# A four-layer graph network on one core: the column half of the diffusion goes into the second search

## The chip, the cores and the metric

One core of a Trainium2 chip runs the whole program in one launch. The metric is the device time in microseconds (us). The engines are TensorE (PE; its weight loads are PEld), VectorE (DVE), ScalarE (ACT), GpSimd (POOL) and SyncE (SP), which only issues DMAs here. Each runs its own instructions in order and they meet by semaphores.

## The reference

x is 1354 x 256 and adj 1354 x 1354, sparse, with weights on its diagonal. Each of four layers adds a term to x, computed from h = relu(layernorm(x)). Layer 0 is `(1-t) * support + t * (adj @ support)`. Layer 2 is an attention with 8 heads and layer 3 a gated pair of graph products. The change lies in layer 1 and the end of layer 0. Layer 1:

```python
S = S + eye
Rf = S / S.sum(axis=1, keepdims=True)   # rows
Rb = S / S.sum(axis=0)[:, None]         # columns
for s in range(2):
    A = nucleus_softmax(Xa)    # keep the largest weights of each row up to 0.9 of its mass
    Xf, Xb, Xa = Rf @ Xf, Rb @ Xb, A @ Xa
    Z = Z + Xf @ U1[s] + Xb @ U2[s] + Xa @ U3[s]
Y = h + Z                      # then a layernorm with gamma and beta
```

## The kernel before, in words

The 1354 rows are cut into T = 11 tiles of up to 128. `rows_b` holds adj and later the softmax weights by rows, `adjT` the transposed adjacency, and `hT` the transposed h or S h. Everything in this stage is fp32 but the logits, which are products of fp16 halves.

**End of layer 0.** SyncE stores the transposed adjacency to HBM in three column chunks (2.56, 2.56 and 1.65 MB and their tails) and then the bias of layer 2, a tile at a time, from a ring of two in `bias_ring`. GpSimd makes each bias tile with two instructions (L473, L476) and waits before the third tile for the first store. Behind the last tile it makes v = x + beta (L481), which SyncE spills to HBM. VectorE finishes x and its layernorm (L1151, L1157), adds the identity to the diagonal of `adjT` (L1213), and then takes the low halves of the projections (`take_low`, L1229). The logits need those. The PE program waits for the diagonal (`s_s_ready`) ahead of `logits(0)`.

**Layer 1, one step.** `project_qk` makes the projections, and ScalarE copies them out (L884). `logits` (L606) makes a tile in 6 matmuls, VectorE takes its maximum (L1237) and ScalarE its exponential (L893). Then comes the search for each row's cut: `halve` is run 7 times in the first step and 10 in the second. Each halving scans every tile (L1266), adding up what lies above a candidate (L1251), and does some small instructions (L1283 to L1287). In the first step VectorE scans all 11 tiles. In the second it scans 7, and ScalarE the other 4 in two passes each (L915), in a hardware loop. `threshold` and one more scan end the search; two flags are reduced over the 128 partitions by GpSimd (`any_row`, L464), and VectorE branches on them. `attention` then masks, transposes and multiplies tile by tile.

**The diffusion.** Beside logits(0) TensorE makes the first of six groups of S h (L650), one product behind each tile, and then the other five. For U1 and then for U2 it makes, in a tile's bank, hT times both steps' weights, 512 columns (L537). ScalarE takes the first half as a part of y into a ring of four (`part`, L933), and the second half, scaled by the row or column sums, into v (L955). Then 11 products of S with v follow (L531, 22 half-matmuls each), of which each is again a part. GpSimd adds all parts to y, 44 in the first step (L490). `any_row(0)` is queued behind these on GpSimd. The PSUM banks 6 and 7 take turns for all of it, and a bank is free when its take is done (`step_freed`). hT lies in `slot_t`, which is used again for the transposed Xa after the first attention step. SyncE reads the bias back when step `DIFFUSED` is made, then y, then Wk.

## Time and profile before

| | |
|---|---|
| Median of 3 runs (lowest, highest) | 1866.24 us (1860.56, 1868.79) |
| The profiled execution | 1866.5 us, span 1864.7 us |
| PE busy, DVE busy, ACT busy, POOL busy | 81%, 65%, 42%, 11% of the span |
| First search, without and with its threshold | 171.1 to 316.3, to 380.5 us |
| Second search, without and with its threshold | 524.6 to 654.8, to 718.3 us |
| Mean granted clock of TensorE | 0.901 |

All times in the text are counted from the start of the span. A row of a timeline has start, length, engine, line, operation, and, in brackets, how long the engine was idle before and what ended that. A table of stages has, behind the stretch and its length, the busy us and the number of instructions (x) of PE, PEld, DVE, ACT and POOL, then TensorE's granted clock as a share of full, the DMA engines' busy share and GB/s. A group of lines has its busy us and the mean ns of one. The clock is 1.00 at 2.4 GHz and 0.50 at 1.2 GHz.

### The profile page before, as it was taken

The page shows a single profiled execution, that of the slowest core. Times are in us where ns is not written, and L with a number is a line of the kernel's source. Part 1 is how long each engine was busy: PE and PEld are TensorE (multiplying, and loading weights), DVE is VectorE, ACT ScalarE, POOL GpSimd, SP SyncE. Part 2 cuts the span into 40 slices and gives each one's busy share as a digit, 9 for nine tenths or more (in the row PEclk, how much of TensorE's full clock was granted, in tenths as well). Part 3 has the DMA queues.
Part 4 walks back from the last instruction along what each step waited for, and adds up shares of the span by engine and source line. Part 5 has one row for each costly group of instructions (what it writes and reads, how often), then busy time and mean ns, then how long its engine had stood idle before and what let it go on. Part 6 is the DMA issues. An engine that isn't in the chain of part 4 may idle for free.

```text
span 1864.7 us, 24981 instructions
## 1 busy us (share of the span) xinstructions
PE 1506.7 (81%) x10081; PEld 1145.7 (61%) x10081; DVE 1203.7 (65%) x1998; ACT 787.2 (42%) x1191; POOL 210.6 (11%) x157
## 2 busy tenths in 40 slices
PE   5969999579800003768999999999999999998998
PEld 5833586467200002657686777868687786966787
DVE  3377999942479998985646556464655646466481
ACT  4724202064488803555434344343444444344220
POOL 3690425100100000330000000000000000000001
PEclk8989999789755555978999999999999999999999
DMA  8312000300100000110543525163452525378000
GB/s 314 122 77 70 1 0 1 152 6 30 46 0 0 0 0 0 46 51 1 103 70 70 102 34 113 31 110 58 84 89 49 103 36 104 53 159 184 1 4 27
DMA packets 269379, 116.69 MB, mean 63 GB/s; under 512 B 248614, under 2 KB 260376, under 8 KB 268500
## 3 DMA queue, kind: packets, MB, share of 16 engines
q1 hardware_dynamic: 269268, 115.14, 26.7%
q8 instruction: 79, 1.29, 0.3%
q14 instruction: 32, 0.26, 0.0%
HBM read 36.39 MB, written 17.44 MB: 29 GB/s over the span
## 4 chain that ended last, share of the span: by engine, by line
PE 71%; issue 16%; DVE 8%; ACT 3%; DMA 1%; POOL 0%; SPq 0%; DVEq 0%; POOLq 0%; ACTq 0%
PE psum L694 27%; PE psum L760 17%; PE psum L531 14%; PE psum L537 5%; PE psum L632 3%; PE psum L650 3%; DVE slot_u L1383 2%; DMA slot_b<-in_adj 1%; DVE slot_b L1398 1%; DVE slot_k L1385 1%; PE psum L640 1%; PE psum L606 1%; DVE slot_a L1213 1%; DVE small L1146 0%; DVE slot_r L1512 0%
## 5 line engine op out<-in xcount | busy, mean ns | idle before, releaser
L760 PE MATMUL psum<-slot_h,slot_p 128*128 128x256 f16 (+2 forms) x2904 | 330.5, 272 | 0.6 <-DVE slot_x L1521 0.6
L694 PE MATMUL psum<-slot_k,slot_v 128*128 128x512 f16 (+2 forms) x1584 | 318.0, 355 | 12.7 <-DVE slot_b L1512 6.9
L760 PEld LDWEIGHTS psum<-slot_h,slot_p 128*128 128x128 f16 (+2 forms) x2904 | 286.1, 99 | 35.2 <-DVE slot_x L1521 0.9
L640 PE MATMUL psum<-ident,slot_b 128*128 128x128 f32 (+3 forms) x242 | 37.4, 315 | 270.5 <-DVE slot_b L1398 270.5
L694 PEld LDWEIGHTS psum<-slot_k,slot_v 128*128 128x128 f16 (+1 forms) x1584 | 156.8, 99 | 156.3 <-DVE slot_b L1512 8.2
L1266 DVE SCALAR_TENSOR_TENSOR slot_p<-slot_b,small 128x1354 f32<-128x1354 f32 (+1 forms) x147 | 242.2, 1713 | 1.8 <-DVE small L1251 1.6
L1074 ACT ACTIVATE psum<-psum,small 128x1354 f32<-128x1354 f32 (+1 forms) x88 | 119.9, 1362 | 271.5 <-DVE small L1497 271.5
L640 PEld LDWEIGHTS psum<-ident,slot_b 128*128 128x128 f32 (+3 forms) x242 | 32.3, 165 | 275.9 <-DVE slot_b L1398 274.7
L694 PE MATMUL psum<-slot_t,slot_b 128*128 128x170 f16 x2304 | 175.6, 237 | 2.5 <-DVE slot_t L1464 2.5
L694 PEld LDWEIGHTS psum<-slot_t,slot_b 128*128 128x128 f16 x2304 | 173.1, 97 | 3.2 <-DVE slot_t L1464 2.8
L1493 DVE CUSTOM_DVE_ANT_0 psum<-psum,slot_a 128x1354 f32<-128x1354 f32 (+1 forms) x88 | 138.2, 1571 | 37.1 <-PE psum L694 37.1
L531 PE MATMUL psum<-slot_v,slot_a 128*128 128x256 f32 (+3 forms) x726 | 157.6, 379 | 1.8 <-ACT slot_v L955 1.8
L531 PEld LDWEIGHTS psum<-slot_v,slot_a 128*128 128x128 f32 (+3 forms) x726 | 134.6, 186 | 25.4 <-ACT slot_v L955 3.6
L508 POOL TENSOR_TENSOR slot_x<-slot_x,slot_p 128x256 f32<-128x256 f32 (+1 forms) x11 | 8.0, 725 | 1018.5 <-ACT slot_p L1131 1018.5
L915 ACT ACTIVATE psum<-slot_b,small 128x1354 f32<-128x1354 f32 (+1 forms) x80 | 110.0, 1375 | 16.0 <-DVEq L1261 16.0
L490 POOL TENSOR_TENSOR slot_x<-slot_x,slot_r 128x256 f32<-128x256 f32 (+1 forms) x55 | 67.2, 1226 | 255.0 <-ACT slot_r L933 255.0
L1512 DVE TENSOR_TENSOR slot_r<-psum,slot_r 128x1354 f16<-128x1354 f32 (+1 forms) x44 | 69.0, 1569 | 40.4 <-ACT slot_r L1083 40.4
L1512 DVE TENSOR_TENSOR slot_b<-psum,slot_b 128x1354 f16<-128x1354 f32 (+1 forms) x44 | 69.0, 1569 | 39.9 <-ACT slot_b L1083 39.9
L933 ACT ACTIVATE slot_r<-psum,small 128x256 f32<-128x256 f32 (+1 forms) x55 | 26.1, 474 | 128.8 <-PE psum L531 95.8
L1504 DVE RECIPROCAL small<-small 128x1 f32<-128x1 f32 (+1 forms) x88 | 14.3, 163 | 91.4 <-ACT psum L1074 91.4
L1014 ACT ACTIVATE slot_k<-slot_b,small 128x1354 f16<-128x1354 f32 (+1 forms) x22 | 31.1, 1414 | 99.6 <-DVEq L1369 93.0
L1479 DVE SCALAR_TENSOR_TENSOR slot_v<-psum,slot_v 128x340 f16<-128x340 f32 x64 | 32.8, 512 | 46.1 <-ACT slot_v L1063 46.1
(201 smaller groups left out, 2251.2 us busy)
## 6 DMA issues: line engine op xcount, KB each, us to landing
bias<-slot_u SPq DMA_DIRECT2D x10, 677.0 KB, 3.3
slot_a<-bias SPq DMA_DIRECT2D x1, 6770.0 KB
slot_b<-adj_transposed SPq DMA_DIRECT2D x10, 677.0 KB, 4.9
slot_b<-in_adj SPq DMA_DIRECT2D x2, 2708.0 KB, 15.5
adj_transposed<-slot_a SPq DMA_DIRECT2D x2, 2560.0 KB
slot_w<-in_L_gnn_Wout SPq DMA_DIRECT2D x8, 256.0 KB, 3.1
adj_transposed<-slot_a SPq DMA_DIRECT2D x1, 1650.0 KB
slot_u<-in_L_gnn_U SPq DMA_DIRECT2D x6, 256.0 KB, 4.3
```

The source lines that it names most:

```text
L490: nc.gpsimd.tensor_tensor(y[0:ROWS[t], t, :], (y if stage else h)[0:ROWS[t], t, :], rings[0:ROWS[t], n % 4, :], ALU.add).then_inc(s_y_add, 1)
L531: last = nc.tensor.matmul(dst, lhs[0:ROWS[k], k, t * P:t * P + ROWS[t]], rhs[0:ROWS[k], k, :], start=(k == 0), stop=(k == T - 1))
L537: last = nc.tensor.matmul(dst, lhs[:, kd, t * P:t * P + ROWS[t]], w[:, kd, :], start=(kd == 0), stop=(kd == KD - 1))
L632: last = nc.tensor.matmul(dst, pT[0:ROWS[k], t % 2, k, 0:ROWS[t]], rhs[0:ROWS[k], k, :], start=(k == 0), stop=(k == T - 1))
L640: last = nc.tensor.transpose(bank(3 * (t % 2) + b)[0:ROWS[k], i * P:i * P + ROWS[t]], rows_b[0:ROWS[t], t, k * P:k * P + ROWS[k]], ident[0 ...
L694: last = nc.tensor.matmul(dst, lhs(pl), rhs(pr), start=(first and n == 0 and m == 0), stop=(final and n == len(pieces) - 1 and m == len(PA ...
L760: last = nc.tensor.matmul(dst, pT2[n % 2][0:ROWS[k], part, k, 0:ROWS[i]], vw[0:ROWS[k], other, k, :], start=(part == HI and k == 0 and oth ...
L915: nc.scalar.activation(psum[0:r, 3 * m * BANK:3 * m * BANK + N], rows_b[0:r, t, :], func, bias=cand[0:r, t:t + 1], scale=-1.0, accum_out=s ...
L1074: nc.scalar.activation(logits_of(n, r), logits_of(n, r), ACT.Exp, bias=neg_top[0:r, t:t + 1], scale=2.0, accum_out=total[0:r, t:t + 1]).th ...
L1266: nc.vector.scalar_tensor_tensor(out=(junk, junk_a)[t % 2][0:r, :], in0=rows_b[0:r, t, :], scalar=cand[0:r, t:t + 1], in1=rows_b[0:r, t, : ...
L1493: nc.vector.tensor_tensor_reduce(out=logits_of(n, r), in0=logits_of(n, r), in1=bias[0:r, t, :], scale=1.0, scalar=-3.0e38, op0=ALU.add, op ...
L1512: nc.vector.tensor_tensor(att16[n % 2][0:r, LO, 0:N], logits_of(n, r), att16[n % 2][0:r, HI, 0:N], ALU.subtract).then_inc(s_att_lo, 1)
```

## The change

1. The stores take turns: bias tiles 0 and 1, chunk 0 of the transposed adjacency, tiles 2 and 3, chunk 1, tile 4, chunk 2, and the rest of the tiles.
2. All six groups of S h are made behind logits(0). The wait for the diagonal moves behind the logits.
3. `diffuse` replaces the two rounds. hT times the second step's weights (256 columns) gives v. Then one bank accumulates hT times the first step's weights and S times v, 13 matmuls a tile (26 half-matmuls). The row half (U1) runs in the first search: ScalarE writes the scaled sum straight to y, and GpSimd adds h, 11 additions. The column half (U2) runs in the second search.
4. ScalarE's share of the second search is written out instead of looped, and `take_cols` stands between its passes: behind each second pair of passes two takes, until the 11 tiles of v2 are taken, then one (a `part`, which GpSimd adds), until 11 of these are taken.
5. `any_row` runs on TensorE: two transposes into one row of PSUM, and VectorE takes the maxima from there.
6. hT stays in `slot_t` through the second search. The transposed Xa goes to `slot_h` (`xaT`), and so does v2 after it. SyncE's loads of Wk, y and bias wait until the column half is made (`COLS_DONE`). `equal_sums[0]` moves to `slot_r`.

```diff
+            for b, tiles in enumerate((range(0, 2), range(2, 4), range(4, 5))):
+                store_bias(tiles)
+                store_adjT(b)
+            store_bias(range(5, T))
...
-            sp.wait_ge(s_step, DIFFUSED)
+            sp.wait_ge(s_x_out, 32)
+            sp.wait_ge(s_step, COLS_DONE)
+            for u in range(2):
+                sp.dma_start(stage_in[u], Wk[u * P:(u + 1) * P, :]).then_inc(s_stage[u], 16)
+            sp.dma_start(h[:, 0:TL, :], rows_of(y_dram, 0, TL)).then_inc(s_x_back, 16)
+            sp.dma_start(h[0:RL, TL, :], y_dram[TL * P:N, :]).then_inc(s_x_back, 16)
             sp.dma_start(bias[:, 0:TL, :], rows_of(bias_dram, 0, TL)).then_inc(s_adj_again, 16)
...
-                pool.wait_ge(s_flags, s + 1)
-                nc.gpsimd.partition_all_reduce(flags_all, flags, P, bass.bass_isa.ReduceOp.max).then_inc(s_flags_all, 1)
...
+            for t in range(T):
+                pool.wait_ge(s_step_taken, 6 + T + t + 1)
+                nc.gpsimd.tensor_tensor(y[0:ROWS[t], t, :], y[0:ROWS[t], t, :], h[0:ROWS[t], t, :],
+                                        ALU.add).then_inc(s_y_add, 1)
             n = 0
-            for stage in range(6):
+            for stage in range(3):
...
+            def any_row(s):
+
+                pe.wait_ge(s_flags, s + 1)
+                for part in range(2):
+                    last = nc.tensor.transpose(bank(0)[0:1, part * P:(part + 1) * P], flags[:, part:part + 1], ident[:, :])
+                last.then_inc(s_flags_tr, 1)
+
+            def diffuse(u, w):
+
+                for t in range(T):
+                    step_done(times_hT(bank(step_bank(), D, ROWS[t]), u[:, :, 1, :], t))
+                pe.wait_ge(*step_freed(steps_made[0] - 1))
+                for t in range(T):
+                    dst = bank(step_bank(), D, ROWS[t])
+                    for kd in range(KD):
+                        nc.tensor.matmul(dst, hT[:, kd, t * P:t * P + ROWS[t]], u[:, kd, 0, :], start=(kd == 0), stop=False)
+                    for k in range(T):
+                        last = nc.tensor.matmul(dst, adjT[0:ROWS[k], k, t * P:t * P + ROWS[t]], w[0:ROWS[k], k, :],
+                                                start=False, stop=(k == T - 1))
                     step_done(last)
 
-            project_qk(0)
+            project_qk(0, hT)
+            logits(0)
             pe.wait_ge(s_s_ready, 1)
-            logits(0, first_group)
...
+            diffuse(u1, v)
+            any_row(0)
             attention_step(0, h)
...
+            project_qk(1, xaT)
             logits(1)
+            diffuse(u2, v2)
+            any_row(1)
             attention_step(1, v)
...
+            def take_cols(n):
+
+                product, t = divmod(n, T)
+                r = ROWS[t]
+                b = next_step()
+                if product:
+                    part(bank(b, D, r), col_inv[0:r, t:t + 1], r)
+                else:
+                    nc.scalar.activation(v2[0:r, t, :], bank(b, D, r), ACT.Copy,
+                                         scale=col_inv[0:r, t:t + 1]).then_inc(s_step_taken, 1)
+
+            cols_taken = 0
+            for i in range(FAST[1]):
+                act.wait_ge(s_cand, i + 1)
+                for n in range(T - MINE[1]):
+                    for m in range(2):
+                        share_pass(i, n, m)
+                    if n % 2:
+                        due = min(2 * (cols_taken // 2 + 1), T) if cols_taken < T else cols_taken + 1
+                        for n_col in range(cols_taken, min(due, 2 * T)):
+                            take_cols(n_col)
+                        cols_taken = min(due, 2 * T)
...
-                dve.wait_ge(s_flags_all, s + 1)
-                link(nc.vector.tensor_copy(flags_int, flags_all))
+                dve.wait_ge(s_flags_tr, s + 1)
+                link(nc.vector.reduce_max(flags_all[0:1, :], bank(0, 2 * P, 1).rearrange("p (f n) -> p f n", f=2), AX_X))
+                link(nc.vector.tensor_copy(flags_int[0:1, :], flags_all[0:1, :]))
```

## Rows read from the trace of the kernel before

**Rows 1.** The page's part 4, the chain of the whole span by engine.
```profile
PE 71%; issue 16%; DVE 8%; ACT 3%; DMA 1%; POOL 0%; SPq 0%; DVEq 0%; POOLq 0%; ACTq 0%
```

**Rows 2.** Table of stages: length, busy us of each engine, clock, DMA share.
```profile
171.10:316.30 145.20, 142.82 (x508) 94.31 (x507) 140.66 (x182) 27.94 (x64) 56.32 (x36) 1.00 0.00 1
316.30:380.50 64.20, 35.34 (x164) 29.73 (x162) 59.33 (x84) 3.78 (x8) 8.81 (x9) 0.79 0.29 115
524.60:654.80 130.20, 0.00 (x0) 0.00 (x0) 119.34 (x199) 113.64 (x160) 0.00 (x0) 0.50 0.00 0
```

**Rows 3.** The chain around 300 us, and ScalarE's timeline at 209 us.
```profile
299.10 52.55 PE psum L531 x242
...
208.79 0.48 ACT L933 ACTIVATE slot_r<-psum,small 128x256 f32<-128x256 f32 x1 [2.16 <-PE psum L537]
209.16 0.47 ACT L955 ACTIVATE slot_v<-psum,small 128x256 f32<-128x256 f32 x1
```

**Rows 4.** Timelines of GpSimd at 377 us and of TensorE at 40 us.
```profile
377.73 0.37 POOL L464 PARTITION_ALL_REDUCE small<-small  x1 [24.78 <-DVE small L1357]
...
40.43 0.41 PE L561 MATMUL psum<-ident,slot_k 128*64 128x128 f32 x2 [0.53 <-ACT slot_a L845]
```

**Rows 5.** Timelines of VectorE and ScalarE, end of a second-search step.
```profile
575.26 0.16 DVE L1276 SCALAR_TENSOR_TENSOR small<-small 128x4 f32<-128x4 f32 x1 [0.39 <-ACT psum L915]
...
576.94 1.39 ACT L915 ACTIVATE psum<-slot_b,small 128x1354 f32<-128x1354 f32 x1 [1.71 <-DVEq L1261]
```

**Rows 6.** VectorE's groups of lines, first search, then second search.
```profile
L1266 DVE SCALAR_TENSOR_TENSOR slot_p<-slot_b,small 128x1354 f32<-128x1354 f32 (+1 forms) x77 | 132.9, 1791 | 0.2
...
L1283 DVE TENSOR_TENSOR small<-small 128x11 f32<-128x11 f32 x7 | 2.8, 401 | 0.2
...
L1266 DVE SCALAR_TENSOR_TENSOR slot_p<-slot_b,small 128x1354 f32<-128x1354 f32 x70 | 109.3, 1626 | 1.6 <-DVE small L1251 1.6
...
L1283 DVE TENSOR_TENSOR small<-small 128x11 f32<-128x11 f32 x10 | 1.7, 171 | 0.3
```

**Rows 7.** Table of two single steps of the first search.
```profile
189.70:208.22 18.52, 17.98 (x51) 9.19 (x50) 17.82 (x27) 1.64 (x3) 0.00 (x0) 1.00 0.00 0
231.73:252.10 20.37, 20.37 (x96) 17.90 (x95) 19.68 (x27) 2.37 (x5) 6.94 (x5) 1.00 0.00 1
```

**Rows 8.** GpSimd's timeline, 60 to 137 us: start, length, idle before.
```profile
64.72 4.78 POOL L473 TENSOR_SCALAR slot_u<-slot_b 128x1354 f32<-128x1354 f32 x1 [33.04 <-DMA bias<-slot_u]
...
133.92 3.03 POOL L476 TENSOR_TENSOR slot_u<-slot_u,slot_b 74x1354 f32<-74x1354 f32 x1
```

**Rows 9.** SyncE's timeline of DMA issues, 30 to 150 us.
```profile
30.30 0.38 SPq L352 DMA_DIRECT2D adj_transposed<-slot_a  x1
...
52.69 84.54 SPq L358 DMA_DIRECT2D bias<-slot_u  x11
```

**Rows 10.** The chain in order of time, 100 to 180 us: start, length.
```profile
105.94 3.65 DVE small L1151
...
110.06 2.64 DVE small L1157
...
117.92 15.14 DVE slot_a L1213 x11
```

**Rows 11.** Timelines: ScalarE at 128 us; TensorE, logits(0), then logits(1).
```profile
128.44 0.45 ACT L884 ACTIVATE slot_k<-psum 128x330 f16<-128x330 f32 x1 [0.51 <-PE psum L591]
...
136.68 2.52 PE L606 MATMUL psum<-slot_k 128*128 128x512 f16 x6 [8.28 <-DVE slot_k L1229]
...
163.09 1.45 PE L606 MATMUL psum<-slot_k 128*74 128x512 f16 x6
...
485.98 2.78 PE L606 MATMUL psum<-slot_k 128*128 128x512 f16 x12 [1.16 <-DVE slot_k L1229]
490.76 5.03 PE L606 MATMUL psum<-slot_k 128*128 128x512 f16 x12 [2.00 <-ACT slot_b L893]
...
514.41 2.62 PE L606 MATMUL psum<-slot_k 128*74 128x512 f16 x6 [0.88 <-ACT slot_b L893]
```

More of the change, by code:

```diff
@@ L347, in _, with store_bias, store_adjT @@
             sp.dma_start(beta_b, beta.partition_broadcast(P)).then_inc(s_gb_in, 16)
-            for b, (c0, cw) in enumerate(CHUNKS):
+            def store_bias(tiles):
+                for t in tiles:
+                    sp.wait_ge(s_bias, t + 1)
+                    sp.dma_start(bias_dram[t * P:t * P + ROWS[t], :],
+                                 bias_ring[t % 2][0:ROWS[t], :]).then_inc(s_bias_out[t % 2], 16)
+            def store_adjT(b):
+                c0, cw = CHUNKS[b]
                 sp.wait_ge(s_adjT_act, (6, 11, 17)[b])
@@ L593, in project_qk, with logits @@
                         last.then_inc(s_proj, 1)
-            def logits(s, beside=None):
+            def logits(s):
                 pe.wait_ge(s_proj_taken, 6 * (s + 1))
@@ L608, in logits @@
                     last.then_inc(s_logit, 1)
-                    if beside:
-                        beside(t)
             steps_made = [0]
@@ L646, in attention_step @@
                 product(T - 1)
-            def first_product(dst, kd, c, k):
-                c0, cw = CHUNKS[c]
-                return nc.tensor.matmul(dst, h[0:ROWS[k], k, kd * P:(kd + 1) * P], adjT[0:ROWS[k], k, c0:c0 + cw],
-                                        start=(k == 0), stop=(k == T - 1))
-            def first_group(k):
-                last = first_product(bank(6), 0, 0, k)
-                if k == T - 1:
+            def any_row(s):
[3 more added lines that the diff above has]
+                last.then_inc(s_flags_tr, 1)
@@ L657, in first_group @@
                     step_done(last)
-            project_qk(0)
+            project_qk(0, hT)
+            logits(0)
             pe.wait_ge(s_s_ready, 1)
-            logits(0, first_group)
             for kd in range(KD):
-                for c, (c0, cw) in enumerate(CHUNKS):
-                    if kd or c:
-                        dst = bank(step_bank(), cw)
-                        for k in range(T):
-                            last = first_product(dst, kd, c, k)
-                        step_done(last)
+                for c0, cw in CHUNKS:
+                    dst = bank(step_bank(), cw)
+                    for k in range(T):
+                        last = nc.tensor.matmul(dst, h[0:ROWS[k], k, kd * P:(kd + 1) * P],
+                                                adjT[0:ROWS[k], k, c0:c0 + cw], start=(k == 0), stop=(k == T - 1))
+                    step_done(last)
@@ L904, in halved_ratios, with share_pass @@
                                          ratios[:, (i - 1) * T:i * T] if i else span0, ACT.Sqrt).then_inc(s_ratio, 1)
[L906 to L917 removed]
+            def share_pass(i, n, m):
+                t = MINE[1] + n
+                r = ROWS[t]
+                func, sums = ((ACT.Relu, excess), (ACT.Sign, signs))[m]
+                if n:
+                    act.wait_ge(s_excess, i * (2 * (T - MINE[1])) + 2 * n + m - 1)
+                nc.scalar.activation(psum[0:r, 3 * m * BANK:3 * m * BANK + N], rows_b[0:r, t, :], func,
+                                     bias=cand[0:r, t:t + 1], scale=-1.0,
+                                     accum_out=sums[0:r, t:t + 1]).then_inc(s_excess, 1)
             def split_high(u):
@@ L1041, in _ @@
             halved_ratios(1)
-            share_search(1)
+            def take_cols(n):
+                product, t = divmod(n, T)
+                r = ROWS[t]
+                b = next_step()
[15 more added lines that the diff above has]
+                        cols_taken = min(due, 2 * T)
+            for n_col in range(cols_taken, 2 * T):
+                take_cols(n_col)
             attention(1)
@@ L1408, in finish @@
                     if stage == NORM_Y:
-                        norm_var(s_y_add, 5 * T + quad[-1] + 1, tiles)
+                        norm_var(s_y_add, 3 * T + quad[-1] + 1, tiles)
                         return
```

90 lines of the change are left out of this document (27 added, 63 removed).

## The prediction

> **What bounds the kernel now.** I read the chain of work first, then the table of stages, then the engines' timelines where two stages meet. The chain puts 71% of the span on TensorE [rows 1], but most of that is layer 2, which the change leaves alone. In layer 1 the searches set the time. From 171.1 to 316.3 us VectorE is busy 140.7 of 145.2 us; TensorE is busy as well, yet its last diffusion product ends at 351.65 [rows 2, 3], while VectorE reaches its flags at about 377.6 [rows 4]. So moving TensorE's work out of the first search shortens nothing by itself: it has 26 us of slack there. In the second search TensorE does nothing and ScalarE and VectorE are busy 114 and 119 of 130 us [rows 2]. At the end of a step VectorE waits 0.39 us for ScalarE's last pass, and ScalarE then 1.71 us for the next candidate [rows 5]. **ScalarE bounds that step, and the moved takes are put onto ScalarE.** That is the cost side. The gain side is GpSimd.
>
> **GpSimd slows VectorE.** The same scan (L1266) takes 1791 ns on average in the first search and 1626 in the second, and the small instruction L1283 401 against 171 [rows 6]. A step of the first search without GpSimd lasts 18.52 us, one with five separate additions beside it 20.37 [rows 7]: 1.85 / 5 = 0.37 us for an addition. The seven steps would take 7 x 18.52 = 129.6 us undisturbed, so the 36 additions in the 145.2 us [rows 2] cost 15.6 us. The Trainium skill ("SBUF — State Buffer", Who interferes with whom) says that a VectorE instruction with two SBUF inputs and a GpSimd one that reads SBUF shut each other out for a whole instruction. By that each addition left would cost up to its full length, 0.7 us or more, not the 0.37 of the rows, and the forecast would be some 4 us later.
>
> **Stores taking turns.** GpSimd waits 33.04 us, until 64.72, for its ring [rows 8]: the bias stores are issued from 52.69 on, behind three stores of the transposed adjacency that begin at 30.30 [rows 9]. From 64.72 to 133.92 + 3.03 = 137.0 it makes nine tiles, 8.03 us each, without a wait. In the new order the first bias store goes at 30.3; I let it land by 35. The three large stores (7.2 MB) need at most 52.69 - 30.30 = 22.4 us, so one holds up a bias store by no more than a tile's 8 us. The nine tiles then end at 35 + 9 x 8.03 = 107 (106 to 112), the additions of beta near 115.
> On the chain GpSimd holds up L1151 for 3.65 us and L1157 for 2.64, which take 0.17 elsewhere, and the diagonal addition L1213: 15.14 us for 11 small instructions [rows 10]. While the last tile runs to 107, the first two stay partly blocked: I take 4.2 us back of 6.0 (0 to 6.0). The diagonal, some 0.2 us an instruction once GpSimd rests, ends near 117, long before ScalarE's last copy of the projections at 128.9 (124.7 now), and take_low follows that copy directly. So the first logits start near 125.4 and not at 136.68 [rows 10, 11]: **-11.2 us** (-7 to -13). Were the diagonal still slow, 7 of these would be gone.
>
> **The first group leaves the logits.** Its matmuls fill TensorE's gaps now. Without it logits(0) is built as logits(1) is: there, after an idle stretch of 2.00 us, 12 matmuls take 5.03 us, half speed, and stay so. The last tile starts 26.41 us after the first in logits(0) and 28.43 in logits(1), and takes 1.45 against 2.62 [rows 11]. I take 2.0 + 1.2 = **+3.2 us** (0 to 4). The group itself, 12 us, goes into TensorE's slack: its first-search work ends near 290, well before the flags.
>
> **Fewer additions in the first search.** Eleven stay, spread over products of 5.6 us: 11 x 0.37 = 4.1 us of 15.6, **-11.5 us** (-7 to -13).
>
> **Flags by TensorE.** Now GpSimd's reduction takes 0.37 us behind the last flag [rows 4]. It becomes two transposes (0.41 us for such a pair at the full clock, more at the lower) and a VectorE maximum over 256 columns of one partition (no row; I estimate 0.3, above the 0.17 of a small instruction), with one handover more: about 0.7 us longer (0 to 1.5). It happens twice: **+1.4 us**.
>
> **The column half in the second search.** ScalarE makes two takes behind every second pair of passes until 11 are made, then one. Those behind a step's last pass lie in the 1.71 us that it waits anyway [rows 5]. Those in mid-step are exposed: two in each of steps 1 to 3, one in each of steps 4 to 9, together 12. A copy of 256 columns holds ScalarE 0.37 us before the next starts [rows 3]: 4.4 us (up to 12 x 0.47 = 5.6). Eleven additions of GpSimd come back here. The six in mid-step meet a VectorE that waits 0.39 + 0.37 us: nothing. The five behind the last pass run beside the small instructions, which nothing covers: 0.4 us each [rows 6], 2.0 (0 to 5).
> Is TensorE in time? A product is 22 half-matmuls with the adjacency and 4 with hT; 242 of them take 52.55 us at the full clock [rows 3], so 26 take 5.65, and ScalarE wants one every 6.8 us. Two PSUM banks keep it one ahead. Only the first product, behind the last v2 take and from the low clock, can be late: it takes 5.65 us at the full clock and 11.3 at half speed, I take the middle, 8.5, and ScalarE asks after 7.2: 1.3 us late (0 to 4). The second search together: **+7.7 us** (4.4 to 15). SP's loads of Wk, y and bias now wait for COLS_DONE, in step 9; their first users are in attention(1) and layer 2, behind the threshold, whose twin takes 61 us [rows 2], so this costs nothing; without that cover the 7.3 MB of bias would cost its 20 to 40 us.
>
> **The sum.** -11.2 + 3.2 - 11.5 + 1.4 + 7.7 = -10.4 us. The profiled execution took 1866.5 us (span 1864.7), in practice the median of the runs, 1866.24. Forecast: **1856.1 us**. A measurement of this kernel tells about 0.5%, 9.3 us, from no change, so the forecast lies right at that edge.
>
> **Rivals.**
> *A, slower: TensorE paces the second search.* At logits(1) bursts with gaps of only 0.88 us run at half speed to the end [rows 11], and the new bursts have gaps too. At half speed 11 products take 11 x 11.3 = 124 us from about 40 us into the search, so they end at 164, where the search would be over at 138: about 27 us more, **1882 us**. Against it: a slow product leaves no gap, and gapless work of the same kind runs at 1.00 [rows 2]. It decides from a mean product of 6.8 + 10.4 / 11 = 7.7 us on. Chance 0.10. The Trainium skill ("TensorE: Matmul & The Clock Gate", A second HAM failure mode: psum-queue depth-cycling) describes short idling between matmul groups, as banks cycle, as enough to make the clock swing.
> *B, better: nearly all added work is hidden.* The logits keep the full clock, both small instructions come free, flags cost nothing, and of the second search only the 4.4 us of takes remain: -13.0 - 11.5 + 4.4 = -20.1, **1846 us**. For it: each of these terms has a bound of nothing. Against it: all must fall together. Chance 0.18.
> *C, the turns don't free GpSimd.* If each bias store still lies behind an adjacency store, GpSimd ends near 137 as now, and the 11.2 us vanish: **1867 us**. Against it: the 33.04 us are one single wait, and the nine tiles behind it have none [rows 8]. Chance 0.12.
> The forecast's own case has 0.60 and its own range of 1850 to 1862.
>
> **How the numbers follow.** The range 1845 to 1868 takes in the forecast's case, most of B and of C, and leaves A out. Faster than 1856.9: B and somewhat over half of the forecast's case, 0.51. Slower than 1875.6: A, 0.10. Between: 0.39.
>
> **What would show it.** Right: GpSimd's long wait shrinks to a few us and its last tile ends near 107; L1213 lasts some 2 us; logits(0) start near 125, then run at half speed; L1266 averages about 1680 ns in the first search; a step of the second search takes 13.8 us at first, 13.4 to 13.9 later, and 13.1 in the tenth; ScalarE waits for TensorE once, 1 to 2 us. Wrong: ScalarE waiting several us at each product beside a clock of 0.5 to 0.7 (A); GpSimd making bias tiles past 120 us (C); steps above 14.5 us with no wait for TensorE, which would put the cost of the returned additions wrong.

## The result: 0.5% faster, 0.4 us from the forecast, with one step of the sum wrong in size

Eight executions of the changed kernel took 1855.7 us in the median (1854.1 to 1858.2), and the kernel before 1866.2 (1856.9 to 1868.8, eight runs beside it). The ratio is 0.9953 with a 95% interval of 0.9935 to 0.9972: faster by 0.3% to 0.65%. The forecast was 1856.1 us and 1845 to 1868. The profiled execution took 1854.06 us, its span 1852.2 against 1864.7 before.

Stages between the same instructions of both kernels, in us. "Logits" runs from the first matmul of L606 to the first candidate (L1275; before: L1251); "halving" from there to the end of the Fori loop; "threshold" from there to the start of the last flag; "flags" from there to ScalarE's first mask (L1013; before: L1014). The last column is the start of layer 2's first product (L700; before: L694).

| kernel | first logits start | logits(0) | halving 1 | threshold 1 | flags(0) | to logits(1) | logits(1) | halving 2 | threshold 2 | flags(1) | layer 2 starts |
|---|---|---|---|---|---|---|---|---|---|---|---|
| before | 136.68 | 34.46 | 145.20 | 61.09 | 3.12 | 105.43 | 38.38 | 130.55 | 60.61 | 2.82 | 848.36 |
| after | 127.75 | 36.75 | 134.23 | 60.58 | 3.69 | 104.74 | 35.34 | 137.48 | 60.58 | 3.38 | 835.02 |
| difference | -8.93 | +2.29 | -10.97 | -0.51 | +0.57 | -0.69 | -3.04 | +6.93 | -0.03 | +0.56 | -13.34 |

**GpSimd.** Its timeline in the kernel after (start, length, idle before) answers to [rows 8]:

```profile
37.11 4.78 POOL L474 TENSOR_SCALAR slot_u<-slot_b 128x1354 f32<-128x1354 f32 x1 [5.52 <-DMA bias<-slot_u]
...
69.72 4.79 POOL L474 TENSOR_SCALAR slot_u<-slot_b 128x1354 f32<-128x1354 f32 x1 [0.53 <-DMA bias<-slot_u]
...
79.06 4.78 POOL L474 TENSOR_SCALAR slot_u<-slot_b 128x1354 f32<-128x1354 f32 x1 [1.41 <-DMA bias<-slot_u]
...
107.93 3.03 POOL L477 TENSOR_TENSOR slot_u<-slot_u,slot_b 74x1354 f32<-74x1354 f32 x1
110.92 7.74 POOL L482 TENSOR_TENSOR slot_v<-slot_x,slot_r 128x256 f32<-128x256 f32 x11
```

The one wait of 33.04 us is 5.52 now, and two of 0.53 and 1.41 us come in behind it. The last tile ends at 110.96, not at 137.0. That is 26 us earlier, but the first logits start only 8.9 us earlier. Before, they waited for the diagonal, which ended at 117.92 + 15.14 = 133.06 [rows 10], and for take_low behind it. Now they wait for ScalarE's last copy of the projections, which ends at 127.09, against 128.9 before. ScalarE's timeline in the kernel after:

```profile
126.64 0.45 ACT L890 ACTIVATE slot_k<-psum 128x330 f16<-128x330 f32 x1 [0.51 <-PE psum L591]
```

So 1.8 of the 8.9 us come from earlier copies and the rest from the diagonal. VectorE's timeline shows what is left of the block that I hoped to see partly gone, and that the diagonal, now under the additions of beta, takes 4.61 us in place of 15.14 [rows 10]:

```profile
105.07 2.80 DVE L1175 TENSOR_SCALAR small<-small 128x3 f32<-128x3 f32 x1
...
108.36 2.62 DVE L1181 SCALAR_TENSOR_TENSOR small<-small 128x3 f32<-128x3 f32 x1
...
115.36 4.61 DVE L1237 TENSOR_TENSOR slot_a<-slot_a,ident 128x128 f32<-128x128 f32 x11
```

**The stages.** The table of stages of the kernel after: logits(0), first halving, threshold and flags, logits(1), second halving. Its columns are stretch, length, busy us of PE, PEld, DVE, ACT and POOL with instruction counts, granted clock, DMA share and GB/s:

```profile
127.75:164.50 36.75, 31.47 (x78) 8.92 (x79) 19.43 (x27) 19.68 (x31) 0.00 (x0) 0.63 0.10 34
164.50:298.73 134.23, 116.96 (x451) 83.23 (x449) 129.69 (x183) 13.68 (x28) 15.68 (x11) 0.96 0.00 1
298.73:363.00 64.27, 0.58 (x2) 0.09 (x2) 59.23 (x85) 0.00 (x0) 0.00 (x0) 0.50 0.00 0
467.74:503.08 35.34, 24.44 (x74) 7.83 (x74) 19.50 (x27) 20.30 (x34) 0.00 (x0) 0.75 0.00 0
503.08:640.56 137.48, 82.39 (x322) 65.78 (x322) 124.32 (x200) 121.67 (x182) 9.30 (x11) 0.79 0.20 76
```

Against [rows 2], GpSimd has 11 instructions left in the first halving instead of 36 and TensorE's products stand in the second. VectorE's groups of lines, first halving and then second (count, busy us, mean ns), answer to [rows 6]:

```profile
L1290 DVE SCALAR_TENSOR_TENSOR slot_p<-slot_b,small 128x1354 f32<-128x1354 f32 (+1 forms) x77 | 124.0, 1677 | 0.2
...
L1307 DVE TENSOR_TENSOR small<-small 128x11 f32<-128x11 f32 x7 | 2.0, 288 | 0.2
...
L1290 DVE SCALAR_TENSOR_TENSOR slot_p<-slot_b,small 128x1354 f32<-128x1354 f32 x70 | 112.1, 1664 | 1.6 <-DVE small L1275 1.6
...
L1309 DVE TENSOR_TENSOR small<-small 128x11 f32<-128x11 f32 x10 | 3.8, 378 | 0.3
```

The scan falls from 1791 to 1677 ns where additions were taken away (about 1680 was forecast) and rises from 1626 to 1664 where they were put. In the second halving one small instruction, L1309, now averages 378 ns instead of 171. The steps last 13.80 us three times, 14.40, 13.85 four times, 13.43 and 12.84; before each took 13.08 and the last 12.85.

### The profile page after: what moved, and what is told of

Read it like the earlier page. It is cut to its first block, busy times and chain, and to the rows that moved or that the text cites. A ratio compares the mean times of both kernels' runs of the same rounds, so it can differ in the third digit from the quotient of the medians.

```text
span 1852.2 us, 24970 instructions
## 1 busy us (share of the span) xinstructions
PE 1522.3 (82%) x10173; PEld 1168.5 (63%) x10173; DVE 1207.1 (65%) x2000; ACT 776.6 (42%) x1169; POOL 170.2 (9%) x133
## 4 chain that ended last, share of the span: by engine, by line
PE 63%; DVE 17%; ACT 9%; issue 9%; DMA 1%; DVEq 0%; SPq 0%; POOL 0%; POOLq 0%; ACTq 0%
PE psum L700 27%; PE psum L766 17%; PE psum L531 8%; ACT psum L919 5%; PE psum L630 3%; PE psum L537 3%; DVE slot_p L1372 2%; DVE slot_p L1328 2%; DVE small L1331 2%; DVE slot_u L1408 2%; DMA slot_b<-in_adj 1%; PE psum L606 1%; DVE slot_p L1290 1%; DVE slot_b L1423 1%; PE psum L591 1%
## 5 line engine op out<-in xcount | busy, mean ns | idle before, releaser
L700 PE MATMUL psum<-slot_k,slot_v 128*128 128x512 f16 (+2 forms) x1584 | 318.0, 355 | 12.7 <-DVE slot_b L1538 6.9
L700 PEld LDWEIGHTS psum<-slot_k,slot_v 128*128 128x128 f16 (+1 forms) x1584 | 156.8, 99 | 156.3 <-DVE slot_b L1538 8.2
L1290 DVE SCALAR_TENSOR_TENSOR slot_p<-slot_b,small 128x1354 f32<-128x1354 f32 (+1 forms) x147 | 236.1, 1670 | 1.8 <-DVE small L1275 1.6
L700 PE MATMUL psum<-slot_t,slot_b 128*128 128x170 f16 x2304 | 176.2, 238 | 2.5 <-DVE slot_t L1490 2.5
L700 PEld LDWEIGHTS psum<-slot_t,slot_b 128*128 128x128 f16 x2304 | 173.6, 98 | 3.2 <-DVE slot_t L1490 2.8
L1013 ACT ACTIVATE slot_k<-slot_b,small 128x1354 f16<-128x1354 f32 (+1 forms) x22 | 31.1, 1415 | 151.8 <-DVEq L1394 145.1
L494 POOL TENSOR_TENSOR slot_x<-slot_x,slot_r 128x256 f32<-128x256 f32 (+1 forms) x33 | 32.7, 992 | 487.2 <-ACT slot_r L937 487.2
L700 PE MATMUL psum<-slot_w,slot_u 128*128 128x256 f16 (+1 forms) x528 | 61.5, 272 | 1.2 <-DVE slot_u L1505 1.2
```

Of the source, the lines that this page charges most:

```text
L700: last = nc.tensor.matmul(dst, lhs(pl), rhs(pr), start=(first and n == 0 and m == 0), stop=(final and n == len(pieces) - 1 and m == len(PA ...
L1290: nc.vector.scalar_tensor_tensor(out=(junk, junk_a)[t % 2][0:r, :], in0=rows_b[0:r, t, :], scalar=cand[0:r, t:t + 1], in1=rows_b[0:r, t, : ...
```

## Experiments

My theory, from the prediction: the gain is GpSimd, which is free earlier (turns) and adds less beside VectorE's scans, and the move of the column half into the second search is a cost. The rival: the gain of the first search comes from moving TensorE's work out of it, and the order of the stores only shifts a wait. The first four kernels ran on one chip in turn, the next four as well, and the last four too. Each ratio is against the kernel before as it ran beside them (medians 1866.2, 1866.2 and 1866.0 us). Stage lengths are from one profile each, with the bounds of the table above:

| kernel | first logits start | logits(0) | halving 1 | threshold 1 | flags(0) | logits(1) | halving 2 | threshold 2 | flags(1) | layer 2 starts | total, median |
|---|---|---|---|---|---|---|---|---|---|---|---|
| before | 136.68 | 34.46 | 145.20 | 61.09 | 3.12 | 38.38 | 130.55 | 60.61 | 2.82 | 848.36 | 1866.2 |
| after | 127.75 | 36.75 | 134.23 | 60.58 | 3.69 | 35.34 | 137.48 | 60.58 | 3.38 | 835.02 | 1855.7 |
| after, again | 127.03 | 37.14 | 134.42 | 60.59 | 3.69 | 37.27 | 137.92 | 60.57 | 3.38 | 836.82 | 1856.2 |
| turns alone | 126.61 | 32.04 | 145.17 | 61.09 | 3.12 | 36.62 | 130.75 | 60.59 | 2.82 | 834.22 | 1852.6 |
| no turns | 136.74 | 38.77 | 134.20 | 60.60 | 3.68 | 37.29 | 138.26 | 60.58 | 3.38 | 848.52 | 1865.7 |
| group in logits(0) | 127.83 | 32.04 | 134.29 | 60.57 | 3.69 | 38.41 | 138.21 | 60.60 | 3.38 | 835.04 | 1853.0 |
| flags by GpSimd | 127.31 | 35.77 | 134.37 | 60.61 | 3.12 | 38.40 | 138.17 | 60.58 | 2.82 | 836.61 | 1856.4 |
| small additions | 126.78 | 36.33 | 129.27 | 60.58 | 3.69 | 38.37 | 135.92 | 60.58 | 3.38 | 831.18 | 1850.2 |
| takes behind passes | 127.30 | 36.76 | 134.40 | 60.59 | 3.68 | 35.62 | 140.68 | 60.65 | 3.39 | 838.22 | 1859.9 |
| three edits | 127.30 | 32.01 | 134.30 | 60.58 | 3.13 | 37.33 | 140.97 | 60.81 | 2.81 | 834.04 | 1855.0 |
| columns first | 127.20 | 36.96 | 134.23 | 63.44 | 3.69 | 36.33 | 130.53 | 60.60 | 3.38 | 831.27 | 1850.7 |
| takes split | 127.64 | 36.55 | 134.26 | 60.58 | 3.68 | 37.53 | 131.43 | 62.95 | 3.39 | 832.97 | 1850.6 |
| takes split, group, flags | 127.75 | 32.03 | 134.31 | 60.59 | 3.12 | 38.40 | 131.43 | 62.82 | 3.52 | 829.49 | 1847.4 |
| columns first, group, flags | 127.20 | 32.03 | 135.23 | 61.99 | 3.13 | 37.26 | 130.52 | 60.60 | 2.82 | 825.12 | 1844.5 |

**1. The turns alone.** The kernel before, with this in SyncE's program:

```diff
-            for b, (c0, cw) in enumerate(CHUNKS):
...
-            for t in range(T):
...
+            for b, tiles in enumerate((range(0, 2), range(2, 4), range(4, 5))):
+                store_bias(tiles)
+                store_adjT(b)
+            store_bias(range(5, T))
```

> The kernel before with one edit: the layer-0 stores take turns; diffusion, takes and flags stay where they were. Theory of the prediction (the turns free GpSimd, which sets the start of logits(0)): GpSimd's wait for a bias buffer falls from 33.0 us to 5.5, as in the changed kernel, logits(0) starts at about 127.7 us instead of 136.7, every later mark follows by the same 9 us, and the total is about 1857.3 us, 0.995 of before. Rival (the gain comes from the work moved out of the first search, and the turns only shift a wait): the total stays within 2 us of before.

Measured: 1852.6 us (1852.5 to 1853.0), ratio 0.9938 (0.9915 to 0.9961). GpSimd's wait is 5.19 us, the logits start 10.1 us earlier, and logits(0) besides is 2.4 us shorter than before, which I had not expected. **This one edit brings more than the whole change**: its slowest run is 1.1 us below the fastest run of the kernel after. So all the other edits together cost about 3 us. The table of stages of this kernel, logits(0) and the first halving:

```profile
126.61:158.65 32.04, 32.04 (x102) 10.86 (x103) 19.53 (x27) 20.03 (x32) 0.00 (x0) 1.00 0.14 50
158.65:303.82 145.17, 142.78 (x508) 94.27 (x507) 140.63 (x182) 28.03 (x64) 56.20 (x36) 1.00 0.00 1
```

and the same stage of the kernel before, where the first burst begins behind 8.28 us of idling (1.16 in experiment 1), its first six matmuls take 2.52 us and not 1.42 [rows 11], and the clock of the stage is 0.92:

```profile
136.68:171.14 34.46, 34.46 (x102) 11.40 (x103) 19.54 (x26) 19.36 (x31) 7.77 (x12) 0.92 0.31 98
```

**2. The change without the turns.** The kernel after, with SyncE's old loops (the diff above, reversed).

> The changed kernel with the old order of stores (all of the transposed adjacency, then all bias tiles). Theory: GpSimd waits 33 us again and logits(0) starts at about 136.7 us; the rest keeps its lengths, so about 1864.7 us, +9 on the changed kernel and within 2 us of before. Rival (search work is what matters, the queue order is hidden): stays at 1856 to 1858 us.

Measured: 1865.7 us (1859.5 to 1868.2), ratio 0.9993 (0.9975 to 1.0012); the wait of 33.10 us is back and the logits start at 136.74. Experiments 1 and 2 agree: the rest of the change is worth nothing without the turns, and something below nothing with them. The half of the rival that made the order of the stores a mere shift of a wait is refuted.

**3. The first group back beside logits(0).**

```diff
-            logits(0)
             pe.wait_ge(s_s_ready, 1)
...
+            logits(0, first_group)
...
```

Here first_group makes one step of the first product of S h behind each row tile, as the kernel before did.

> The changed kernel with the first product group of S h back between the row tiles of logits(0). Theory of the prediction (the group lay inside waits of TensorE and cover for it is lost when it goes: +2.3 us between the start of logits(0) and the first candidate): the first candidate comes 2.3 us earlier, at about 162.2 us, and the total is about 1853.4 us. Rival (the 2.3 us are the clock, which this stage loses for another reason): the stage keeps its 36.7 us and the total its 1855.7.

Measured: 1853.0 us (1848.5 to 1854.6), ratio 0.9928 (0.9903 to 0.9953). The stage falls from 36.75 to 32.04 us, 4.7 and not 2.3. The total met the expected 1853.4 all the same: it fell by only 2.7 us, and layer 2 starts where it did, since logits(1), which the edit does not touch, took 38.41 us in this profile and not 35.34. TensorE's timeline in the kernel after, logits(0), bursts of 12 matmuls:

```profile
132.53 4.21 PE L606 MATMUL psum<-slot_k 128*128 128x512 f16 x12 [2.00 <-ACT slot_b L899]
137.56 5.10 PE L606 MATMUL psum<-slot_k 128*128 128x512 f16 x12 [0.81 <-ACT slot_b L899]
143.46 5.10 PE L606 MATMUL psum<-slot_k 128*128 128x512 f16 x12 [0.81 <-ACT slot_b L899]
149.37 5.10 PE L606 MATMUL psum<-slot_k 128*128 128x512 f16 x12 [0.81 <-ACT slot_b L899]
155.28 2.62 PE L606 MATMUL psum<-slot_k 128*74 128x512 f16 x6 [0.81 <-ACT slot_b L899]
```

and in experiment 3, the end of the same stage:

```profile
149.32 1.42 PE L606 MATMUL psum<-slot_k 128*128 128x512 f16 x6
150.67 1.12 PE L674 MATMUL psum<-slot_a,slot_h 128*128 128x512 f32 x2
151.79 1.46 PE L606 MATMUL psum<-slot_k 128*74 128x512 f16 x6
```

Six matmuls take 2.55 us with 0.81 us of idling behind every twelve, and 1.42 us where the group fills the idling. The table of stages of experiment 3 shows a clock of 1.00 in place of 0.63:

```profile
127.83:159.87 32.04, 32.04 (x102) 10.86 (x103) 19.53 (x27) 20.03 (x32) 0.00 (x0) 1.00 0.11 40
```

The group is work that keeps the engine from idling: eleven pairs of matmuls of 1.12 us, 12.3 us in all, make the stage 4.7 us shorter. The table of all kernels bears this out: with the turns and the group the stage took 32.01 to 32.04 us in five profiles, with the turns and without the group 35.77 to 37.14 in seven. The Trainium skill ("TensorE: Matmul & The Clock Gate", A second HAM failure mode: psum-queue depth-cycling) names short idling between matmul groups as banks cycle as what makes the clock swing and costs throughput. The trace agrees on the loss, with 0.81 us gaps at a clock of 0.50; the clock did not swing here but stayed there to the end of the stage. In the second search, where I had made it rival A, nothing of the kind paced the products.

**4. Flags by GpSimd again.** The transposes of any_row go, and GpSimd's PARTITION_ALL_REDUCE comes back behind its search's additions.

> The changed kernel with both flag reductions on GpSimd again, queued there behind the additions of their search. Theory: last flag to the first mask of ScalarE falls from 3.69 and 3.38 us by 0.57 each; the rest keeps its marks; total -1.1 us, 1854.6. Rival (flags went to TensorE because GpSimd's queue holds them up now): the reduction starts late, behind a queued addition, and the total is equal to the changed kernel's or above it.

Measured: 1856.4 us (1852.7 to 1857.2). The two flag stages fall by 0.57 and 0.56 us, as expected, and the total doesn't: in this profile logits(1), which the edit doesn't touch, takes 38.40 us and not 35.34. So the stage was settled, the total was not. What the flags cost in the kernel after can be read there (timeline around 360 us), against 0.37 us [rows 4]:

```profile
359.53 0.58 PE L650 MATMUL psum<-ident,small 128*1 128x128 f32 x2 [76.98 <-DVE small L1381]
360.15 0.41 DVE L1383 TENSOR_REDUCE small<-psum 1x2 f32<-1x256 f32 x1 [0.68 <-PE psum L650]
360.60 0.16 DVE L1384 CAST small<-small 1x2 int32<-1x2 f32 x1
```

**5. Additions of one column.** In both searches GpSimd's y additions are made over 1 of 256 columns, so the kernel leaves the other 255 columns of these sums out. The first search's addition is shown, the second's is cut in the same way:

```diff
-                nc.gpsimd.tensor_tensor(y[0:ROWS[t], t, :], y[0:ROWS[t], t, :], h[0:ROWS[t], t, :],
+                nc.gpsimd.tensor_tensor(y[0:ROWS[t], t, 0:1], y[0:ROWS[t], t, 0:1], h[0:ROWS[t], t, 0:1],
...
```

> The changed kernel with GpSimd's additions during both searches cut to 1 of 256 columns (11 additions of h to y, 11 of the second search's parts); the sum they should make is left out, every wait and semaphore stays. Theory (an addition beside VectorE costs the search 0.37 to 0.46 us): the 11 additions of the first halving give back 4 to 5 us of its 134.2, so 129.6; in the second search the steps with an addition behind the last pass (4 to 8) fall by about 0.4 us each; together -6 to -7 us, total about 1849. Rival (each addition is hidden beside ScalarE's share and costs nothing in the second search; in the first it costs 0.2 us): -2 us at most, total 1853.5 or more.

Measured: 1850.2 us (1848.8 to 1851.9), ratio 0.9919 (0.9900 to 0.9938). The first halving falls to 129.27 us: (134.23 - 129.27) / 11 = 0.45 us for an addition, and (145.20 - 129.27) / 36 = 0.44 for those of the kernel before. The prediction had 0.37. Additions of one column still ran, but the steps beside them took 18.50 to 18.56 us, no more than a step with none. In the second halving steps 5 to 8 fall from 13.85 to 13.44: 0.41 us for the addition behind the last pass, while 0.36 above the undisturbed 13.08 stay, which is the take. The undisturbed halving, seven steps of about 18.5 us, is what the prediction had worked out (129.6).

**6. Takes behind the last pass.**

```diff
-                    if n % 2:
-                        due = min(2 * (cols_taken // 2 + 1), T) if cols_taken < T else cols_taken + 1
-                        for n_col in range(cols_taken, min(due, 2 * T)):
-                            take_cols(n_col)
+                for n_col in range(cols_taken, cols_taken + 2):
+                    take_cols(n_col)
+                cols_taken += 2
```

> The changed kernel with ScalarE's takes moved: two behind the last pass of every step of the second search (10 steps, 20 takes) and two behind the loop, instead of up to four a step between its passes. Theory (ScalarE's passes bound a step and takes between them cost 0.36 us each, while takes behind the last pass lie beside VectorE's closing instructions): steps fall from 13.8 to about 13.1 in the first five; in the later five the additions fall on VectorE's closing instructions and keep 0.4 us or more, so 13.5; the second search 133.2 instead of 137.5 us, total about 1851.5. Rival (TensorE's products bound the steps, as the takes only follow them): steps stay at 13.8, and leftover products delay the flags: total 1856 or more.

Measured: 1859.9 us (1857.1 to 1861.5), slower than the kernel after. The first six steps take 13.08 us, as the theory has it, but the seventh 20.54 and the eighth and ninth 13.97. ScalarE's timeline at the seam:

```profile
579.90 0.46 ACT L1051 ACTIVATE slot_h<-psum,small 74x256 f32<-74x256 f32 x1
587.93 0.47 ACT L937 ACTIVATE slot_r<-psum,small 128x256 f32<-128x256 f32 x1 [7.57 <-PE psum L663]
```

The eleventh copy of the first product and the first take of the second stood in one pair. The second product needs all eleven copies, so ScalarE waited 7.57 us for a whole product that could only start then, with the next step's passes queued behind it. My expectation had not looked at that pair. Steps 8 and 9 show that two additions behind a last pass cost 0.89 us.

**7. The column half back in the first search, still accumulated in PSUM.** All of ScalarE's takes of the column half then stand behind those of the row half, and none in the second search.

```diff
-        v2 = h
+        v2 = v
...
             diffuse(u1, v)
+            diffuse(u2, v2)
             any_row(0)
...
             logits(1)
-            diffuse(u2, v2)
```

> The changed kernel with the column half of the diffusion back in the first search, still with its parts accumulated in PSUM (its product is read from the same buffer as the row half's, and the transposed output buffer is loaded later). Theory (fewer additions beside VectorE are the gain, and the move itself only costs): the second search falls back to 130.6 us (-6.9), the first search keeps its 134.2 us of halving within 2 us and its threshold takes up to 4 us more (11 additions beside small instructions), TensorE ends at about 357 us, before the last flag; total 1851 to 1854, 2 to 5 us under the changed kernel. Rival (the gain in the first search is the move of TensorE's work out of it): the first search gets its 11.5 us back, total about 1860.

Measured: 1850.7 us (1850.0 to 1852.5), ratio 0.9923 (0.9905 to 0.9940). Its table of stages, first halving, then threshold and flags up to the last one, then second halving:

```profile
164.16:298.39 134.23, 132.57 (x524) 96.44 (x523) 129.68 (x182) 19.30 (x40) 14.90 (x11) 1.00 0.00 1
298.39:361.83 63.44, 55.70 (x258) 47.45 (x257) 61.36 (x82) 4.79 (x11) 11.79 (x11) 0.97 0.00 1
506.64:637.17 130.53, 0.00 (x0) 0.00 (x0) 119.48 (x200) 113.64 (x160) 0.00 (x0) 0.50 0.00 0
```

The first halving takes 134.23 us to the hundredth as in the kernel after, though TensorE is busy for 132.6 of them and not 117.0. **TensorE's and ScalarE's work beside VectorE is free there; only GpSimd's additions are not.** They fall from 36 to 11 because parts are accumulated in PSUM, and that needed no move. The move itself saves 2.86 us of the first threshold and costs 6.95 of the second halving. The rival's other half, the gain of the first search by moving TensorE's work out of it, is refuted too.

**8. Three edits together** (experiments 3, 4 and 6).

> The changed kernel with three edits: the first product group back beside logits(0), both flag reductions on GpSimd, and ScalarE's takes two by two behind the last pass of each step. Theory: the sum of the three, -2.3 -1.1 -4.3 = -7.7 us, total about 1848. Rival: they overlap or cost elsewhere, total 1852 or more.

Measured: 1855.0 us (1854.0 to 1856.2), ratio 0.9949 (0.9930 to 0.9967). The logits(0) stage (32.01 us) and both flag stages (3.13 and 2.81) came as in experiments 3 and 4; the total missed the expected 1848 by 7 us, since the second halving was 140.97 us with the seventh step at 20.86, the fault of experiment 6.

**9. Takes split.** The takes of the first column product stay behind the passes, two a step, one in the sixth; all of the second's are made behind the loop.

```diff
...
+                for n_col in range(cols_taken, min(cols_taken + 2, T)):
+                    take_cols(n_col)
+                cols_taken = min(cols_taken + 2, T)
```

> The changed kernel with only the 11 takes of the first column product in the loop, two behind the last pass of a step (one in the sixth), and all 11 takes of the parts behind the loop, in the threshold. Theory (the e6 edit failed by one take that waited 7.57 us for the first long product, and by additions beside VectorE's closing instructions at 0.45 us each): all ten steps take 13.08 us, the second search 130.6 us; the threshold grows from 60.6 to about 63.4, as it did with 11 parts in the first one; together -4.1 us, total about 1851.6. Rival (nine long products of 5.6 us are left over and push the flags, which TensorE makes behind them): last flag to masks grows, total 1856 or more.

Measured: 1850.6 us (1848.7 to 1851.8), ratio 0.9920 (0.9905 to 0.9936). Nine steps take 13.08 us, the tenth 13.74, because the first two parts are taken right behind its last pass and their additions meet the closing instructions; the threshold grows by 2.37. TensorE ends at 687.7, 12 us before it is asked for the flags. So the move's 6.9 us fall to 3.3 by placing the takes alone: 0.88 in the halving and 2.37 in the threshold.

**10. Takes split, group and flags.**

> As the kernel with takes of the first product behind the passes and parts in the threshold, plus the first product group beside logits(0) and both flag reductions on GpSimd. Theory: -4.7 -1.1 on that kernel, about 1846. Rival: the reduction on GpSimd waits behind the last additions, total 1849 or more.

Measured: 1847.4 us (1845.8 to 1849.6), ratio 0.9905 (0.9889 to 0.9920), 1.4 us above what was expected, of which flags(1) at 3.52 us has 0.7.

**11. Columns first, group and flags**: experiment 7 with experiments 3 and 4.

> The kernel with the column half back in the first search (accumulated in PSUM), plus the first product group back beside logits(0) and both flag reductions on GpSimd (each queued behind the additions of its search). Theory: the three gains lie in different stages and add up: logits(0) to first candidate 32.0 us instead of 37.0, second search 130.6, flags 3.12 and 2.82 us instead of 3.69 and 3.38; total 1850.7 -4.7 -1.1 = about 1845, with 3 us either way for the clock in the logits stages. Rival (the last product of the column half, now just ahead of the flags, holds the reduction on GpSimd): the stage from last flag to masks grows past 3.7 us, total 1848 or more.

Measured: 1844.5 us (1843.1 to 1845.8), ratio 0.9887 (0.9870 to 0.9904). It beats both kernels, by 21.4 and 11 us, and is the best that I found. It keeps the turns and the accumulation, and undoes the rest of the change. Against the turns alone (experiment 1) the accumulation is thus worth 8.1 us. No run has the accumulation without the turns.

**12. The kernel after, once more.**

> The changed kernel itself once more, as a control for the two stages whose length moved without an edit that explains it. If logits(0) to first candidate (36.75 us) and logits(1) to first candidate (35.34 us) belong to this kernel, the profile repeats both within 0.3 us; if they are set by where the clock's rise falls in that execution, logits(1) comes out elsewhere between 35.3 and 38.4 us, and the total of this profile moves with it.

Measured: 1856.2 us (1854.8 to 1858.1), ratio 0.9953 (0.9937 to 0.9969). TensorE's timeline in logits(1), first in the profile of the kernel after, then in this one:

```profile
474.18 1.43 PE L606 MATMUL psum<-slot_k 128*128 128x512 f16 x6 [0.23 <-ACT slot_b L899]
477.31 4.21 PE L606 MATMUL psum<-slot_k 128*128 128x512 f16 x12 [1.70 <-ACT slot_b L899]
```

```profile
473.61 2.48 PE L606 MATMUL psum<-slot_k 128*128 128x512 f16 x6 [0.23 <-ACT slot_b L899]
476.74 2.55 PE L606 MATMUL psum<-slot_k 128*128 128x512 f16 x6 [0.65 <-ACT slot_b L899]
```

The same kernel, the same place: in one execution the third burst still has the full clock, in the other it loses it at once, and the stage takes 35.34 or 37.27 us. Over all profiles it lay between 35.34 and 38.41. It belongs to the execution, or to the chip that it ran on, and not to an edit.

## Why the forecast came out, and which steps missed

- **Turns, forecast -11.2 us.** The mechanism was right. Experiment 1 has -12.5 us at the first candidate (158.65 against 171.14): -10.1 for the start and -2.4 because logits(0) then has the full clock from its first burst. Experiment 2 has it from the other side, without the group: 175.51 against 164.50, 11.0 us. The working missed in two directions that partly cancelled. One was too hopeful of the start. The ring was free at 37.1 and not at 35, and two further waits of together 1.9 us came, so the last tile ended at 111 and not 107 (the bound was 112). L1175 and L1181 stayed blocked for 2.80 and 2.62 us, so 0.9 of the 4.2 us came back there. The diagonal took 4.61 us and not some 2, but it was done at 120, ahead of the last copy, and cost nothing. The start of logits(0) lay 2.3 us behind the forecast 125.4 (1.2 in experiment 1). The other was left out: the 2.4 us that the clock gives back inside logits(0) stood in no term.
- **The first group, forecast +3.2 us: this step failed in size.** The sum took 2.0 + 1.2 from a comparison of logits(0) and logits(1) before. Experiment 3 has 4.7 us with the turns in, experiment 2 against the kernel before 4.3 without them (38.77 - 34.46), both above the bound of 4. The comparison was made against a logits(0) that was itself slowed by a late clock (0.92); the proper base, 32.04 us, was in no row. In the difference of the two kernels the stage shows only +2.29, because the turns' 2.4 lie in it too. The stage total of the two steps, -8.0 forecast and -6.64 measured, hides this. All this is the price in the stage. In the total it is less sure: 2.7 us in experiment 3, and group and flags together 3.2 us from experiment 9 to 10 and 6.2 from 7 to 11, where the stages would have 5.8.
- **Fewer additions, forecast -11.5 us.** Measured -10.97 in the halving and -0.51 in the threshold. The price of an addition was 0.45 us and not 0.37, so the eleven that stay cost 4.96 us and not 4.1. The 15.6 us for the 36 of before, taken from the whole stage, were nearly right (15.93). The 0.51 of the threshold, where eight additions lay before, was not in the working; it happens to make up for most of the miss.
- **Flags, forecast +1.4 us.** Measured 0.57 + 0.56 = 1.13.
- **The second search, forecast +7.7 us.** Measured +6.93. Takes in mid-step cost 12 x 0.36 = 4.3 (forecast 4.4). The additions at small instructions cost 0.41 each in steps 5 to 8. Step 4 is 1.32 us too long: the take, 0.43 for the first product, which was late by that and not by 1.3, and 0.53 left for the fifth addition. The product took 7.4 us, not 8.5: 2.08 us for its first four matmuls, twice their later 1.03, and 5.57 instead of 4.91 for the rest. In this profile the search came out at the low end. In the four other profiles with the same code there (experiments 2, 3, 4 and 12) the copy waited 0.85 to 0.95 us, step 4 lasted 14.8 to 14.9 us, and the halving took 137.92 to 138.26, +7.4 to +7.7 on the kernel before, as forecast. TensorE's timeline and ScalarE's, kernel after:

```profile
543.44 2.08 PE L661 MATMUL psum<-slot_u,slot_t 128*128 128x256 f32 x4 [4.36 <-ACT slot_h L1051]
545.31 5.57 PE L663 MATMUL psum<-slot_h,slot_a 128*128 128x256 f32 x22
```

```profile
550.91 0.47 ACT L937 ACTIVATE slot_r<-psum,small 128x256 f32<-128x256 f32 x1 [0.43 <-PE psum L663]
```

- **Not in the sum.** Logits(1), -3.04 us in this pair of profiles, is the clock of the execution (experiment 12), as is probably the 0.69 of attention(0), which no edit touches and which lay between 104.3 and 105.5 us in all profiles; that was not tested. With them the two profiled executions differ by 12.4 us, and the medians by 10.5. The five terms add up to -10.4 as forecast; by the experiments they are -12.5, +4.7, -11.5, +1.1 and +6.9, -11.3. That the forecast met the median to 0.4 us is luck: single terms missed by up to 1.5 us and cancelled, and a stage that no edit aims at moved by up to 3 us from one execution to the next.
- **The rivals.** A (TensorE paces the second search) did not occur: the next five products start 5.62 us or less apart, at the full clock, and the eleven took 6.1 us in the mean, below the 7.7 from which A decides. Single ones came near it: the first took 7.4 us, and the ninth, which began behind 1.99 us of idling at 593.00, about 7.6; the step that it lay beside was not longer for it. A's price was worked out too low: the last product would end at 164 us, but the tenth step, 13 us, still lies behind it. C did not occur either. B (nearly all hidden) failed at the group, at the flags, at the two small instructions before the logits, and in the second search, where more than the 4.4 us of takes showed.

What the prediction did not ask is whether the terms need each other. They don't, as far as was run: the turns are worth 12.5 us by themselves; the accumulation is worth 8.6 by the stages (11.5 less the threshold's 2.9) and 8.1 in the medians, beside the turns; and the move and its followers (group out, flags to TensorE) only cost.

## What to carry to other kernels

Price each part of a change by itself, also those that came along only because of another: here two of five parts made all the gain, and a kernel with those two alone is 11 us faster than the one with all. Beside a VectorE that bounds a search, TensorE's and ScalarE's work was free and each 0.72 us addition on GpSimd cost 0.45, so accumulate in PSUM before you move work anywhere. When work goes onto the engine that paces a loop, its place in the step counts as much as its length: behind the last pass a copy was free, between passes it cost 0.36 us, and one copy placed ahead of its product's start cost 7.5.

## What the runs showed of the chip

**GpSimd's additions and VectorE's scans take turns.** In the kernel after, GpSimd's timeline and then VectorE's at 244 us:

```profile
243.83 1.62 POOL L487 TENSOR_TENSOR slot_x<-slot_x,slot_h 128x256 f32<-128x256 f32 x1 [4.89 <-ACT slot_x L958]
```

```profile
243.24 1.63 DVE L1290 SCALAR_TENSOR_TENSOR slot_p<-slot_b,small 128x1354 f32<-128x1354 f32 x1
...
244.79 2.09 DVE L1290 SCALAR_TENSOR_TENSOR slot_p<-slot_b,small 128x1354 f32<-128x1354 f32 x1
```

The addition is issued in the middle of a scan and runs until 245.45, 0.66 us past 244.79, where the next scan begins; that scan takes 2.09 us instead of 1.63, 0.46 more. The eleven additions take 0.93 to 2.15 us beside scans and 0.72 at 238.22 us, where the scans of a step have just ended, and in experiment 5 one of a single column still took up to 1.61 us (GpSimd's timeline):

```profile
276.03 1.61 POOL L487 TENSOR_TENSOR slot_x<-slot_x,slot_h 128x1 f32<-128x1 f32 x1 [4.50 <-ACT slot_x L959]
```

That is the exclusion that the Trainium skill describes ("SBUF — State Buffer", Who interferes with whom): one instruction waits for the whole of the other. Each side pays, GpSimd up to about a scan's length and VectorE 0.41 to 0.46 us. By the Trainium skill alone an addition would have cost its full 0.7 us; the measurement decides for 0.45, about 0.25 us less than its length.

**Short idling kept the clock down.** At 0.81 us of idling behind every 5.10 us of matmuls TensorE worked at half of the full clock (1.2 of 2.4 GHz) from its third burst to the end of logits(0), and 12.3 us of further matmuls in those gaps made the stage 4.7 us shorter. When the clock falls or comes back, though, was not the kernel's alone. With the same logits(0), the profile of experiment 4 has six matmuls in 1.52 us again, from 148.97 on (granted clock 0.90 to 150.50), before the clock is back at 0.50; and two executions of one kernel differed by 1.9 us in logits(1). What decides it stays open.
